# Causal attention: probabilities times values in one piece of 512 queries per key tile

**Profiler page.** How to read it: one execution, slowest core, us unless ns; L and a number is a source line. 1 busy time by engine, 2 the same in 40 slices (tenths; PEclk the granted TensorE clock), 3 DMA queues, 4 the chain that set the end, 5 groups by cost and what they waited for, 6 DMA issues and landing times. The chain is left out here.

```text
span 4056.7 us, 80686 instructions
## 1 busy us (share of the span) xinstructions
PE 3309.2 (82%) x29466; PEld 2128.4 (52%) x29466; DVE 2760.4 (68%) x4317; ACT 2000.6 (49%) x4141; POOL 468.2 (12%) x543
## 2 busy tenths in 40 slices
PE   3957799936545999378999999999999999629995
PEld 2932677715525999333444444444444444319995
DVE  5656465585665555659878888889888873565554
ACT  2726233304412443113867777777777768305441
POOL 1310121132102211120000000000000000002210
PEclk7979899967767999676989999999999999859997
DMA  7413766415312221260000000000000000113223
GB/s 236 147 63 123 83 67 67 43 46 195 105 42 100 104 98 50 95 217 16 10 18 18 25 10 18 18 25 11 17 18 10 10 6 2 42 42 114 92 92 138
DMA packets 221752, 267.05 MB, mean 66 GB/s; under 512 B 19504, under 2 KB 181168, under 8 KB 221232
## 3 DMA queue, kind: packets, MB, share of 16 engines
q1 hardware_dynamic: 210736, 234.01, 21.6%
q0 software_dynamic: 10752, 29.37, 2.0%
HBM read 184.40 MB, written 78.91 MB: 65 GB/s over the span
## 5 line engine op out<-in xcount | busy, mean ns | idle before, releaser
L1791 DVE TENSOR_REDUCE attn_pmax<-attn_psS 128x2 f32<-128x1024 f32 (+3 forms) x1152 | 1289.3, 1136 | 222.3 <-PE attn_psS L1685 132.7
L1769 ACT ACTIVATE attn_prob<-attn_psS 128x512 f32<-128x512 f32 (+3 forms) x2304 | 1166.9, 562 | 495.9 <-PE attn_psS L1704 374.8
L1729 PE MATMUL attn_psO<-attn_prob,causal_values 128*17 128x256 f32 (+2 forms) x8464 | 682.4, 395 | 15.4 <-ACT attn_oT L1775 15.3
L1679 PE MATMUL attn_psS<-causal_K,causal_Q 50*128 50x512 f32 (+3 forms) x2304 | 586.3, 503 | 60.8 <-DVE attn_pmax L1791 47.1
L1704 PE MATMUL attn_psS<-causal_Q,causal_K 50*128 50x512 f32 (+3 forms) x2304 | 512.0, 434 | 19.4 <-ACT attn_prob L1769 17.6
L1679 PEld LDWEIGHTS attn_psS<-causal_K,causal_Q 50*128 50x128 f32 x2304 | 232.6, 194 | 521.3 <-issue 334.8
L1704 PEld LDWEIGHTS attn_psS<-causal_Q,causal_K 50*128 50x128 f32 x2304 | 244.8, 191 | 106.6 <-ACT attn_prob L1769 59.1
L1729 PEld LDWEIGHTS attn_psO<-attn_prob,causal_values 128*17 128x17 f32 x8464 | 142.6, 96 | 260.0 <-issue 129.6
L1645 POOL MEMSET causal_Q<- 2x1024 f32 x64 | 60.5, 945 | 1506.8 <-PE attn_psS L1710 1461.6
L2172 DVE TENSOR_TENSOR favor_a<-favor_psA,favor_mask 128x512 f32<-128x512 f32 x128 | 82.3, 685 | 129.1 <-PE favor_psA L2014 129.1
L637 PE MATMUL top_a_x_psG<-top_a_x_aTp,top_a_x_w1p 128*128 128x320 f32 x768 | 135.2, 312 | 3.0 <-DVE top_a_x_w1p L840 3.0
(11 more groups left out here) (624 smaller groups left out, 5248.8 us busy)
## 6 DMA issues: line engine op xcount, KB each, us to landing
x_normed<-in_L_ffn_w SPq DMA_DIRECT2D x32, 1024.0 KB, 6.4
qk_pairs<-causal_split_parts SPq DMA_DIRECT2D x32, 512.0 KB, 2.7
tokens<-x_normed SPq DMA_DIRECT2D x12, 1024.0 KB, 4.5
x_normed<-expert_outs SPq DMA_DIRECT2D x12, 1024.0 KB, 10.4
qk_parts<-favor_split_parts SPq DMA_DIRECT2D x32, 384.0 KB, 2.7
favor_qs<-qk_parts SPq DMA_DIRECT2D x96, 128.0 KB
favor_ks<-qk_parts SPq DMA_DIRECT2D x96, 128.0 KB
causal_Q<-qk_pairs SPq DMA_DIRECT2D x192, 64.0 KB, 2.3
```

The source lines that it names most:

```text
L1679: mm = nc.tensor.matmul(psS[:, banks[b], 0:w], Q[n % QR][stack, p, qt * P:(qt + 1) * P], K[stack, ring, p, 0:w], start=True, stop=c < i, s ...
L1729: mm = nc.tensor.matmul(psO[32 * h:32 * h + DH + 1, q0:q1], V[:, kt, g * G + h, :], prob[:, prob_unit(n, kt) % PR, h, q0:q1], start=first, ...
L1769: nc.scalar.activation(prob[:, k % PR, 2 * p + b, q0:QB], psS[:, banks_of[ev][b], q0:QB], ACT.Exp, scale=DH ** -0.5).then_inc(s.st_done, 1)
L1791: nc.vector.tensor_reduce(pmax[:, n % 2, qt * G + 2 * p:qt * G + 2 * p + 2, c], psS[:, banks_of[ev][0]:banks_of[ev][0] + 2, 0:w], AX.X, AL ...
```

**Timings so far.**

| what | value |
|---|---|
| time, median of 3 runs | 4060.48 us (4025.64 to 4094.38) |
| profiled execution, its own time | 4058.4 us |
| its span in the trace | 4056.7 us |
| granted TensorE clock, mean over the span | 0.881 of full |
| PE busy | 3309.2 us (82%) |
| DVE busy | 2760.4 us (68%) |
| ACT busy | 2000.6 us (49%) |
| records of L1729, probabilities times values | 8464 (mean 395 ns) |
| records of L1704, scores with keys on partitions | 2304 (mean 434 ns) |

**Computes.**

```python
scores = jnp.einsum('bhqd,bhkd->bhqk', Q, K) / jnp.sqrt(jnp.float32(dk))
scores = jnp.where(causal, scores, NEG)
m = jnp.max(scores, axis=-1, keepdims=True)
e = jnp.exp(scores - m)
attn = e / jnp.sum(e, axis=-1, keepdims=True)
out = jnp.einsum('bhqk,bhkd->bhqd', attn, V)
```

**Modification.** For every key tile whose values were summed in two halves, the first half behind the first score pair of a key tile and the second behind the second, there is now a single piece, where the second half stood. In the tail nothing changes.

```diff
--- before.py
+++ after.py
@@ -1504,8 +1504,6 @@
         _, n, kt, p = ev
         if p == 1:
             alone = at_m == len(maxima)
-            if key_cols(units[n][1], kt) < QB // 2 and not alone:
-                after(3, ("part", n, kt))
             after(3 if alone else 4, ("pv", n, kt))
             if kt == TB * (units[n][1] + 1) - 1:
                 after(3 if alone else 4, ("out", n))
@@ -1527,7 +1525,6 @@
     name = "attn"
     units = attention_units()
     plan = attention_plan(units)
-    in_plan = set(plan)
     max_unit = {ev: n for n, ev in enumerate(e for e in plan if e[0] == "max")}
     banks_of, before = {}, {}
     last_user = [None] * BANKS
@@ -1711,27 +1708,22 @@
                                                       mask_k[side, half, :], start=False, stop=half == 1,
                                                       skip_group_check=True)
                         mm.then_inc(s.st_ready, 1)
-                    elif kind in ("part", "pv"):
+                    elif kind == "pv":
                         kt = ev[2]
                         g, i = units[n]
-                        halves = ("part", n, kt) in in_plan
-                        q0, q1 = key_cols(i, kt), QB // 2 if kind == "part" else QB
-                        if halves and kind == "pv":
-                            q0 = QB // 2
-                        else:
-                            pe.wait_ge(s.st_done, act_done["score", n, kt, 1])
-                        first = kt == 0 and not (halves and kind == "pv")
+                        q0 = key_cols(i, kt)
+                        pe.wait_ge(s.st_done, act_done["score", n, kt, 1])
+                        first = kt == 0
                         if first and n:
                             pe.wait_ge(s.out_done, n)
                         elif first:
                             pe.wait_ge(s.o_zero, 1)
                         for h in range(G):
-                            mm = nc.tensor.matmul(psO[32 * h:32 * h + DH + 1, q0:q1], V[:, kt, g * G + h, :],
-                                                  prob[:, prob_unit(n, kt) % PR, h, q0:q1],
+                            mm = nc.tensor.matmul(psO[32 * h:32 * h + DH + 1, q0:QB], V[:, kt, g * G + h, :],
+                                                  prob[:, prob_unit(n, kt) % PR, h, q0:QB],
                                                   start=first,
                                                   stop=(kt == TB * (i + 1) - 1), skip_group_check=True)
-                        if kind == "pv":
-                            mm.then_inc(s.pv_done, 1)
+                        mm.then_inc(s.pv_done, 1)
                     elif kind == "norm":
                         pe.wait_ge(s.out_done, n + 1)
                         for t in range(TB):
```

**Estimate beforehand.** The score banks' release was to bound score starts: 1.17 + 1.70 = 2.87 us per key tile, 0.32 more than now, +154 us over 482 tiles, taken as about +130 for the diagonal: 4190 us, range 4110 to 4265.

**After the run.** Slower: a run takes 3.3% more time than it did.

With the change the kernel takes 4182.29 us (median of 4 runs, 4177.58 to 4189.23), against 4062.78 us before in the same comparison (median of 4, 4025.64 to 4094.38): a ratio of 1.0327, 95% interval 1.0256 to 1.0398. It is slower by about 120 us.

The account below looks back on a forecast made before the run.

Parts of the forecast that it names:

- this wait: Causal attention, second score pair of a key tile: it waits for the first pair's first exponential; PE idles about 0.45 us.
- The distance of 1.17 us: Three score banks, two per pair: 0.49 us to the exponential, 0.55 to 0.6 for it, about 0.1 for release.
- the 0.72 of the prediction: PE's work between a key tile's two score starts after the change: the score pair and a maximum, 0.72 us.
- Today the half hides this.: Kernel before, between score pairs: the half of the values makes the distance 1.28 us and hides the bank limit of 1.17.
- PE's saving of 0.14 us per key tile: Values on PE: one piece of 512 takes 0.98 us instead of 2 x 0.56, removing 0.14 us per key tile.
- The other side of the forecast: Rival in the attention: bank release binds less, PE's 482 x 0.14 = 67 us is won, about 3993 us; no separate chance.
- The sum: Divided key tiles in the attention: 2.87 us each, 0.32 more than now; 482 full ones would give +154 us.
- cut to 130 for the diagonal: Key tiles near the diagonal: masks fill part of the gap and exponentials are shorter, so +154 becomes about +130 us.
- the distance from the second pair to the next tile's first: PE after the change: score pair, whole piece of values and maximum, 0.38 + 0.98 + 0.34 = 1.70 us.
- nearly the same beat: Long causal attention stretch: score matmuls start 1.28 us apart on PE; a full maximum costs DVE 1225 ns, little idle before.

**Why the prediction was right, and where its terms were off.**

The change made the kernel 120 us slower (4182.29 against 4062.78 us, ratio 1.0327, 95% interval 1.0256 to 1.0398). The main cause: the first half of the values was what PE did while a score bank was being read. Three banks serve score pairs that take two each, so a pair can't start before the first exponential of the pair before has finished, 1.18 us after that pair's start. With the half moved away, PE has 0.64 us of work in that time and idles for the rest; its idle time ended by exponentials ahead of these scores rose from 17.6 to 242.8 us.

*The cause.* The prediction named this wait: that without the half, the second score pair of a key tile would stand idle until the first exponential of the first pair had ended. It is shown three ways. With the halves kept but both moved behind the second score pair the kernel took 4190.62 us against 4049.05, and its attention 1701.9 us, where the change has 1701.8 us: the place is the whole loss, the width none of it. With exponentials of half width in the changed kernel, all other work kept, it took 4051.99 us, and with 64 columns 3993.65 us (130 and 189 us less; the cut to half width gained 77 us in the kernel before), while the distance between the two score starts went from 1.18 to 0.97 and 0.81 us. With a first piece of 128 queries and a second of 384 it took 4100.49 us, between the two, and the distance was again 1.18 us.

*The distance of 1.17 us,* the least that the prediction gave for two score starts. It measured 1.18 us: 0.44 to the exponential's start, 0.60 for it, 0.11 to the weight load, 0.03 to the matmul. PE's own work in it was 0.64 us, not the 0.72 of the prediction, so PE idles 0.55 us and not 0.45; as the ring sets the distance, that doesn't enter the sum.

*"Today the half hides this."* The prediction held that PE's own work alone makes the 1.28 us between score starts in the kernel before. This step missed, by a little: the handover of the bank already lengthened the beat. With exponentials of half width in the kernel before the beat was 1.22 us and the time 3972.10 us against 4049.05. What differs is how long a score pair holds PE: 0.33 us where its weights were loaded 0.23 us ahead, 0.38 us in the kernel before, where the bank came free late and they were loaded 0.08 us ahead, and 0.43 us behind an idle wait, where they were loaded 0.03 us ahead. The pair's exponential starts 0.44, 0.49 and 0.54 us after it. Of the gain in the attention, 43 us came from the full key tiles (both score pairs and the maximum between them at full width), 21 from the other divided ones and 15 from the tiles whose values aren't divided, where the pairs waited for the ring already.

*PE's saving of 0.14 us per key tile.* It was sized from a single piece of 512 (0.98 us) against two separate halves (2 x 0.56). Two halves in a row took 0.99 us, so the width saves nothing; what saves the 0.14 us is that PE comes to the values once per key tile and not twice, and it went into PE's idle time. The other side of the forecast, 3993 us if the ring bound less, counted it in full for 482 tiles; but two maxima of 1.22 us hold DVE for 2.44 us, so a key tile of 2.55 us could have lost 0.11 us at most. With exponentials of 64 columns the changed kernel's key tile was 2.56 us, against 2.44 us with half-width exponentials in the kernel before: even there it won nothing, as PE still waited 0.16 us for the bank.

*The sum.* The forecast took 0.32 us for each of 482 divided key tiles, 154 us, cut to 130 for the diagonal; 4190 us. A full key tile in an undisturbed stretch lost 0.39 us (2.94 against 2.55), because the distance from the second pair to the next tile's first was 1.76 us and not 1.70: the pair behind the wait holds PE for 0.43 us and not 0.38. But by the plan only 318 key tiles are full. The traces give these 893.8 us before and 988.8 after, 95.0 us more or 0.30 each on average (the 53 of them with a row turn, a normalisation or a projection beside them lost only 4 us together); 162 others with a half between their pairs took 31 us more, 0.19 each, and the rest 3 us less. 482 x 0.39 would be 188 us, and the attention grew by 120.6. So the price of a full tile was too low and the cut for the others too small, and the two cancelled: that the forecast came within 8 us of the time is partly luck.

*DVE.* The prediction saw PE and DVE on nearly the same beat. DVE doesn't set it after the change: with every maximum behind the first score halved, 510 us less of DVE work, the changed kernel took 4180.43 us. It didn't quite set it before either. Six reductions took 7.61 us in the timeline of before, so their starts lie 1.28 us apart where one lasts 1.227, with no idle printed; with shorter exponentials in the kernel before six took 7.33 us, 1.22 from start to start, with no gap left. PE's own work in that run comes to 1.22 us as well (0.33 + 0.56 + 0.33), so which of the two sets that beat stays open. A merged row of a timeline hides gaps of 0.05 us, and a mean duration beside a distance between starts shows them.

**What to carry to other kernels.**

Where PE's order is fixed and a ring of PSUM banks is short, work between two users of the ring is cover for the reader of the bank; before it is merged or moved, add up the chain from matmul start to the reader's end and to the next weight load, and compare it with what is left in the gap. Here 1.18 us stood against 0.6 us, and it cost 0.39 us per full key tile though PE's busy time fell by 106 us in the line that was changed. An even spacing was worth more here than fewer instructions, as two engines hand banks to one another each beat. Halving the suspected reader's width in both kernels tells how much of each beat the handover holds; count the stretches that the change doesn't touch apart, as they gain too (18 of the 130 us here).

**What the runs showed of the hardware.**

- Splitting an fp32 matmul of 512 moving columns in two costs nothing when the halves follow one another: 16 records of 256 took 0.99 us, 8 of 512 took 0.98 us. Set apart by other matmuls, each half took 0.56 us. With pieces of 128 and 384 queries a piece held PE for 0.34 and 0.77 us, so the four widths fit 0.13 us each time that PE comes to the values and 0.22 us for each 128 columns of the four heads.
- A weight load that isn't held starts while the matmuls ahead still run. With half-width exponentials in the kernel before, the scores' weights load 0.10 us after the maxima's began; in the kernel before itself they waited 0.27 us, till the bank was free. The score pair then held PE for 0.38 us in place of 0.33:

```profile
2595.89 0.18 PEld L1682 LDWEIGHTS attn_psS<-causal_K,causal_Q 50*128 50x128 f32 x2 [0.42 <-issue]
...
2595.99 0.19 PEld L1707 LDWEIGHTS attn_psS<-causal_Q,causal_K 50*128 50x128 f32 x2
```

```profile
2720.31 0.19 PEld L1679 LDWEIGHTS attn_psS<-causal_K,causal_Q 50*128 50x128 f32 x2 [0.42 <-issue]
...
2720.58 0.22 PEld L1704 LDWEIGHTS attn_psS<-causal_Q,causal_K 50*128 50x128 f32 x2
```

  The Trainium skill, "TensorE: Matmul & The Clock Gate", Part 2, states that TensorE pulls weight loads ahead of matmuls in flight where the row groups don't conflict or the load goes to the background weight buffer. The first of these two traces agrees that loads run ahead: the scores' weights load at 2595.99, and their matmuls start at 2596.22, 0.23 us later. In the second the wait on the bank leaves 0.07 us of that lead.
- An exponential over 512, 384, 256 and 128 columns took 596, 488, 382 and 275 ns in the kernel before: 0.84 ns a column and 0.17 us apart from them.
